# Graph convolution inside a four-layer GNN kernel: where the degree factor and the bias are applied, and where batch norm totals are formed

## What was changed

`ndst` is now made from the full in-degree of an edge's destination: after the forward count two reverse scans and a second exchange over partitions carry the last count of each run back to all its edges. The first pass multiplies the message factor by it before the scan, so that source and destination factors are both in `r_ns`, which the later passes read. The bias becomes a constant, added by one product of 512 columns a chunk ahead of the four weight products. The evacuation is one ScalarE instruction of 512 columns. The nine rows of `r_sq` and their loads are gone. The totals of a pass, its root and its affine pair are formed at the start of the block that follows.

```diff
-                sp.wait_ge(x_a.sem, 4)
-                for r in range(9):
-                    sp.dma_start(linear(r_sq[r]), part[r // 3]).then_inc(stored[0].sem, 16)
-                sp.wait_ge(stored[0].sem, s_base + 16 * 12)
+                sp.wait_ge(stored[0].sem, s_base + 16 * 3)
...
-                link(dve, x_b, dve.scalar_tensor_tensor(out=c_f, in0=q_f, scalar=sml[:, 0, 2:3], in1=c_f,
+                link(dve, dve_link, dve.scalar_tensor_tensor(out=c_f, in0=q_f, scalar=sml[:, 0, 2:3], in1=c_f,
+                                                             op0=ALU.mult, op1=ALU.add))
+
+                link(dve, dve_link, dve.tensor_tensor(e_f, cur, nxt, ALU.not_equal))
+                link(dve, dve_link, dve.tensor_tensor(o_f, cur, nxt, ALU.is_equal))
+                link(dve, dve_link, dve.tensor_tensor(s_f, c_f, e_f, ALU.mult))
+                link(dve, dve_link, dve.tensor_tensor_scan(m_f[:, ::-1], o_f[:, ::-1], s_f[:, ::-1], 0.0,
+                                                           ALU.mult, ALU.add))
+                link(dve, dve_link, dve.tensor_tensor_scan(q_f[:, ::-1], o_f[:, ::-1], z_f[:, ::-1], 1.0,
+                                                           ALU.mult, ALU.add))
+                link(dve, dve_link, dve.tensor_copy(sml[:, 0, 3:4], m_f[:, 0:1]))
+                link(dve, x_b, dve.tensor_copy(sml[:, 0, 4:5], q_f[:, 0:1]))
+                dve.wait_ge(pe_t.sem, 3)
+                link(dve, dve_link, dve.tensor_copy(drow[:, 0:256], ps[0][0:1, 256:512]))
+                link(dve, dve_link, dve.memset(drow[:, 383:384], 0.0))
+                link(dve, x_b, dve.tensor_tensor_scan(drow[:, 256:383][:, ::-1], drow[:, 129:256][:, ::-1],
+                                                      drow[:, 1:128][:, ::-1], 0.0, ALU.mult, ALU.add))
+                dve.wait_ge(pe_t.sem, 4)
+                link(dve, dve_link, dve.tensor_copy(sml[:, 0, 5:6], ps[1][:, 1:2]))
+                link(dve, x_b, dve.scalar_tensor_tensor(out=c_f, in0=q_f, scalar=sml[:, 0, 5:6], in1=m_f,
                                                         op0=ALU.mult, op1=ALU.add))
-
-                link(dve, dve_link, dve.tensor_tensor(e_f, cur, nxt, ALU.not_equal))
                 link(dve, dve_link, dve.tensor_scalar(z_f, cur, float(N), None, ALU.is_lt))
                 link(dve, x_a, dve.tensor_tensor(e_f, e_f, z_f, ALU.mult))
                 dve.wait_ge(act_link.sem, 1)
                 link(dve, x_a, dve.reciprocal(s_f, c_f))
-
-                link(dve, dve_link, dve.tensor_copy(part[0], c_f))
-                link(dve, dve_link, dve.tensor_tensor(c_f, c_f, part[0], ALU.subtract))
-                link(dve, dve_link, dve.tensor_copy(part[1], c_f))
-                link(dve, dve_link, dve.tensor_tensor(c_f, c_f, part[1], ALU.subtract))
-                link(dve, x_a, dve.tensor_copy(part[2], c_f))
...
+        def total_sums(pe):
+
+            pe.wait_ge(sums_out.sem, sums_out.at(1))
+            for q in range(2):
+                for t in range(TPC):
+                    mm = pe.matmul(totals[:, q:q + 1], h2s[:, q, t * P:(t + 1) * P], ones[:, 0:1],
+                                   start=(t == 0), stop=(t == TPC - 1))
+            mm.then_inc(totals_out.sem, 1)
+
+        def total_root(act):
+
+            act.wait_ge(moments_out.sem, moments_out.at(1))
+            act.activation(sml[:, 1, 4:5], sml[:, 1, 3:4], ACT.Sqrt, bias=epsc[:, 0:1]).then_inc(deviation_out.sem, 1)
+            act.wait_ge(affine_out.sem, affine_out.at(1))
+
+        def save_sums(dve):
+
+            dve.tensor_copy(h2s[:, 0, :], ps[6][:])
+            dve.tensor_copy(h2s[:, 1, :], ps[7][:]).then_inc(sums_out.sem, 1)
+
+        def total_affine(dve, l):
+
+            m = sml[:, 1, :]
+            dve.wait_ge(totals_out.sem, totals_out.at(1))
+            link(dve, dve_link, dve.tensor_scalar(m[:, 0:2], totals[:, 0:2], 1.0 / N, None, ALU.mult))
+            link(dve, dve_link, dve.tensor_tensor(m[:, 2:3], m[:, 0:1], m[:, 0:1], ALU.mult))
+            dve.tensor_tensor(m[:, 3:4], m[:, 1:2], m[:, 2:3], ALU.subtract).then_inc(moments_out.sem, 1)
+            dve.wait_ge(deviation_out.sem, deviation_out.at(1))
+            link(dve, dve_link, dve.reciprocal(m[:, 5:6], m[:, 4:5]))
+            link(dve, dve_link, dve.tensor_tensor(aff[:, l, 0:1], m[:, 5:6], w["gamT"][:, l:l + 1], ALU.mult))
+            link(dve, dve_link, dve.tensor_scalar(m[:, 6:7], w["bsT"][:, l:l + 1], 0.0, m[:, 0:1], ALU.max, ALU.add))
+            link(dve, dve_link, dve.tensor_tensor(m[:, 7:8], m[:, 6:7], aff[:, l, 0:1], ALU.mult))
+            dve.tensor_tensor(aff[:, l, 1:2], w["betT"][:, l:l + 1], m[:, 7:8], ALU.subtract).then_inc(affine_out.sem, 1)
+            dve.wait_ge(affine_out.sem, affine_out.at(1))
...
-                            sp.wait_ge(pe_o.sem, pe_o.at(k - 1))
+                            sp.wait_ge(x_b.sem, x_b.at(k - 1))
                             hold(sp, "sp")
-                        sp.dma_start(sq9[:, slot, :], r_sq[:, bass.ds(k * CW, CW)]).then_inc(ld[slot].sem, 16)
...
-                        pe.wait_ge(dve_s.sem, dve_s.at(k + 1))
-                        wait_loads(pe, slot, n, 1)
                         if not early_chunk(k):
                             pe.wait_ge(act_r.sem, act_r.at(k - 1))
+                            hold(pe, "pe")
+                        pe.matmul(tiles(ps[4 + slot][:]), ones9[:], bias9[:, l:l + 1, :].to_broadcast([9, TPC, D]),
+                                  start=True, stop=False, skip_group_check=True)
+                        pe.wait_ge(dve_s.sem, dve_s.at(k + 1))
                         hold(pe, "pe")
                         for t in range(TPC):
-                            pe.matmul(ps[4 + slot][:, t * P:(t + 1) * P], scn[:, slot, t * P:(t + 1) * P],
-                                      gcn_w[:, l, :], start=True, stop=False)
-                            mm = pe.matmul(ps[4 + slot][:, t * P:(t + 1) * P], sq9[:, slot, t * P:(t + 1) * P],
-                                           bias9[:, l, :], start=False, stop=True)
+                            mm = pe.matmul(ps[4 + slot][:, t * P:(t + 1) * P], scn[:, slot, t * P:(t + 1) * P],
+                                           gcn_w[:, l, :], start=False, stop=t == TPC - 1, skip_group_check=True)
                         mm.then_inc(pe_o.sem, 1)
+                    if l:
+                        total_sums(pe)
                     skewed(pe, turn_rows, late)
-                    if radial:
-                        pe.wait_ge(x_j.sem, x_j.at(C))
-                    if l == 0:
-                        pe.wait_ge(x_d.sem, x_d.at(C))
-                    pe.wait_ge(act_e.sem, act_e.at(1))
-                    for q in range(2):
-                        for t in range(TPC):
-                            mm = pe.matmul(totals[:, q:q + 1], acc[:, q * CW + t * P:q * CW + (t + 1) * P],
-                                           ones[:, 0:1], start=(t == 0), stop=(t == TPC - 1))
-                    mm.then_inc(x_f.sem, 1)
...
-                        for t in range(TPC):
-                            op = act.activation(res[:, slot, t, 0:D], ps[4 + slot][:, t * P:(t + 1) * P], ACT.Relu,
-                                                scale=ndst[:, bass.ds(k * TPC + t, 1)])
-                        op.then_inc(act_r.sem, 1)
+                        act.activation(res[:, slot, :, 0:D], tiles(ps[4 + slot][:]), ACT.Relu).then_inc(act_r.sem, 1)
...
-                        dve.tensor_copy(sml[:, slot, 0:TPC], gat[:, c.lap, :, D]).then_inc(x_a.sem, 1)
+                        dve.tensor_tensor(sml[:, slot, 0:TPC], gat[:, c.lap, :, D], ndst[:, bass.ds(k * TPC, TPC)],
+                                          ALU.mult).then_inc(x_a.sem, 1)
+                        dve.tensor_copy(pos2_i[:, bass.ds(k * TPC, TPC)], gat[:, c.lap, :, D + 1])\
+                           .then_inc(x_a.sem, 1)
+                        dve.wait_ge(x_a.sem, x_a.at(3 * k + 1))
+                        hold(dve, "dve")
                         dve.tensor_tensor(tiles(sca[:, slot, :]), gat[:, c.lap, :, 0:D],
-                                          gat[:, c.lap, :, D:D + 1].to_broadcast([P, TPC, D]), ALU.mult)\
-                           .then_inc(x_a.sem, 1)
-                        dve.tensor_copy(pos2_i[:, bass.ds(k * TPC, TPC)], gat[:, c.lap, :, D + 1])\
+                                          sml[:, slot, 0:TPC].unsqueeze(2).to_broadcast([P, TPC, D]), ALU.mult)\
...
+                        save_sums(dve)
+                        dve.wait_ge(sums_out.sem, sums_out.at(1))
                     dve.memset(ps[6][:], 0.0)
                     dve.memset(ps[7][:], 0.0).then_inc(x_h.sem, 1)
+                    if l:
+                        total_affine(dve, l - 1)
                     if l == 0:
                         normed(Chunk(0, 0))
                     skewed(dve, scan, deviate)
                     gather_sums(LAST)
                     dve.wait_ge(pe_s.sem, pe_s.at(C))
```

(67 more changed lines are left out.)

9 lines of the change are left out of this document (3 added, 6 removed).

## The program it belongs to

```python
norm_src = jax.lax.rsqrt(jnp.maximum(deg_out, 1.0))[:, None]
norm_dst = jax.lax.rsqrt(jnp.maximum(deg_in, 1.0))[:, None]
for i in range(4):
    m = h * norm_src
    agg = jax.ops.segment_sum(m[src], dst, num_segments=n)
    h = agg * norm_dst
    h = jax.nn.relu(h @ Ws[i] + bs[i])
    mu = jnp.mean(h, axis=0)
    var = jnp.var(h, axis=0)
    h = (h - mu) * jax.lax.rsqrt(var + 1e-5) * gammas[i] + betas[i]
    h = jax.nn.relu(h)
    xs.append(h)
out = jax.nn.relu(jnp.max(jnp.stack(xs, axis=0), axis=0) @ lin1_w + lin1_b)
```

## Where the time went without the edit

| what | value |
|---|---|
| median of 3 timed runs | 6478.27 us (6473.31 to 6479.79) |
| the profiled execution | 6480.68 us, its span 6479.1 us |
| PE / DVE / POOL / ACT busy over the span | 66% / 75% / 62% / 48% |
| the four GCN passes start at | 1288.2 us (first) to 3020.7 us (fourth) |

### One profiled run, no edit

The page is one execution under the profiler, slowest core; times in us unless marked ns, Lnnn a source line. Parts: engine busy times, 40 slices in busy tenths (PEclk is TensorE's granted clock), DMA queues, the critical chain, the costliest instruction groups (busy, mean ns, idle before and its releaser), DMA issues. The chain is left out here.

```text
span 6479.1 us, 116332 instructions
## 1 busy us (share of the span) xinstructions
PE 4299.1 (66%) x18623; PEld 2880.1 (44%) x18623; DVE 4866.7 (75%) x13184; ACT 3131.8 (48%) x7268; POOL 4019.9 (62%) x3943
## 2 busy tenths in 40 slices
PE   1999100099989997887888788879998677710000
PEld 0777000056656665555555566645554455510000
DVE  3999655488867776887888888878887766647777
ACT  0444333333345554443444677742224888834444
POOL 1776666477766655775765555555553888875554
PEclk9999555555555555555555777789998978755555
DMA  4666799944457876776777889866665666656665
GB/s 128 176 176 173 197 223 203 189 99 102 102 149 195 196 195 165 197 198 162 198 195 185 278 303 303 304 200 197 196 196 139 125 119 120 119 117 180 182 181 160
DMA packets 1122431, 1169.20 MB, mean 180 GB/s; under 512 B 149233, under 2 KB 826965, under 8 KB 1121886
## 3 DMA queue, kind: packets, MB, share of 16 engines
q1 hardware_dynamic: 490756, 613.96, 31.9%
q0 software_dynamic: 169344, 257.55, 22.0%
q10 hardware_dynamic: 462208, 296.52, 14.8%
HBM read 764.54 MB, written 417.01 MB: 182 GB/s over the span
## 5 line engine op out<-in xcount | busy, mean ns | idle before, releaser
L354 POOL DMA_INDIRECT gat<-t_h,pos_i x1176 | 1129.3, 960 | 601.2 <-issue 305.7
L1201 PE MATMUL ps<-gcn_w,scn 128*128 128x128 f32 x3136 | 1186.6, 481 | 116.4 <-DVE scn L1331 106.3
L1201 PEld LDWEIGHTS ps<-gcn_w,scn 128*128 128x128 f32 x3136 | 786.5, 307 | 342.0 <-issue 190.3
L1825 POOL DMA_INDIRECT t_acc<-dev,sidx x392 | 616.4, 1572 | 223.0 <-issue 95.9
L1269 ACT ACTIVATE res<-ps,ndst 128x128 f32<-128x128 f32 x1568 | 448.6, 370 | 510.6 <-PE ps L1203 510.4
L354 POOL DMA_INDIRECT gat<-t_x,dpt_i x392 | 370.1, 944 | 333.2 <-DVE lrg L1565 201.9
L354 POOL DMA_INDIRECT gat<-t_res,endp_i x392 | 369.8, 943 | 327.0 <-ACT ps L2135 227.3
L354 POOL DMA_INDIRECT gat<-t_res,pos_i x392 | 369.8, 943 | 295.1 <-PE ps L1663 168.9
L1331 DVE TENSOR_TENSOR_SCAN scn<-mask,scn,ps 128x512 f32<-128x512 f32 (+1 forms) x388 | 495.5, 1277 | 72.6 <-DVE ps L1327 69.9
L354 POOL DMA_INDIRECT gat<-t_agg,endp_i x392 | 379.8, 969 | 240.1 <-issue 109.4
L354 POOL DMA_INDIRECT gat<-t_x1e,src_i x392 | 401.1, 1023 | 150.6 <-issue 119.2
(11 more groups left out here) (283 smaller groups left out, 10836.3 us busy)
## 6 DMA issues: line engine op xcount, KB each, us to landing
t_h<-res ACTq DMA_DIRECT2D x392, 256.0 KB
lrg<-t_h SPq DMA_DIRECT2D x392, 256.0 KB
t_acc<-zer SPq DMA_DIRECT2D x294, 256.0 KB
brd<-r_ns SPq DMA_DIRECT2D x294, 256.0 KB
lrg<-t_acc SPq DMA_DIRECT2D x294, 256.0 KB
lrg<-e_src SPq DMA_DIRECT2D x196, 256.0 KB
t_res<-dev ACTq DMA_DIRECT2D x196, 256.0 KB
lrg<-t_res SPq DMA_DIRECT2D x196, 256.0 KB
```

The source lines that it names most:

```text
L354: pool.indirect_dma_start(gat[:, c.lap, t, 0:width], None, table, bass.IndirectOffsetOnAxis(ap=index[:, at:at + 1], axis=0))\
L1201: pe.matmul(ps[4 + slot][:, t * P:(t + 1) * P], scn[:, slot, t * P:(t + 1) * P], gcn_w[:, l, :], start=True, stop=False)
L1825: pool.indirect_dma_start(t_acc[lane], bass.IndirectOffsetOnAxis(ap=sidx[:, at:at + 1], axis=0), summed_rows[:, k % RING, t, :], None, com ...
```

## Measured

Change in run time: -2.3%.

The changed kernel takes 6331.39 us (median of 4 runs, 6324.43 to 6339.86) against 6479.03 us of the kernel before on the same chip (6473.31 to 6492.13). The ratio is 0.977, with a 95% interval of 0.9751 to 0.9789: 148 us or 2.3% faster.

A forecast was written before the change was run, and what follows sets the result against it. The prediction took GpSimd's gathers to bound the first pass, TensorE the second, a ring over two chunks the third and fourth; 76 + 39 + 24 = 139 us takes 6478 to about 6340 us, range 6300 to 6395.

The forecast's parts named there:

- Second pass, forecast at 39 us less: Second pass, TensorE 96% busy: four bias products go, one of 512 columns comes, net 0.4 us over 98 chunks, 39 us.
- Third and fourth pass, forecast at 76 us less: Third and fourth pass: a chunk goes from 5.42 to 5.03 us, 0.39 us over 196 chunks, 76 us.
- a ring over two chunks: Third and fourth pass: scan, weight products, evacuation, deviation, next scan but one set the rhythm; about 1.3 us comes off.
- 5.03 us a chunk: Third and fourth pass: expected time of a chunk after the change, down from 5.42 us.
- floor of 4.88 us: Third and fourth pass: GpSimd's busy and issue time, 1129.3 + 305.7 us over 294 chunks, as the next limit.
- First pass, forecast to gain nothing: First pass: GpSimd's gathers, 5.31 us a chunk, are its whole length; VectorE's added factor product must fit below that.
- The rival: VectorE slows first pass 0.3 us a chunk (29 us), other passes gain nothing, slower clock: 6495 us; chance of slower 0.02.
- Borders, forecast at 24 us less: Pass ends: totals overlap the next block's first gather, some 7 us go at three borders, a little at the fourth.
- The preparation of the degree factors: Preparation: gives up nine small stores, gains two scans and an exchange; near zero.

## Review

### Why the prediction came out right, and where it was wrong

The kernel was forecast at 6340 us and took 6331 us. That the total came within 9 us is luck, as its errors nearly offset each other; the reading of what binds each pass held, but that the gathers of the first pass would keep their length did not.

The main cause of the outcome is the order of TensorE's products. Before the change four bfloat16 bias products of nine rows alternated with four float32 weight products, and a tile advanced by 0.94 us, a chunk's products by 3.73 us. Grouped by kind, they take 2.62 us with the same work, at the same granted clock of 0.50. With nothing but this order changed, the kernel before fell from 6486 to 6371 us, 115 of the 148 us of the whole change. And with the alternation put back into the changed kernel, it took 6386 us, and the second pass 592 us instead of 528 us. The short evacuation alone took the kernel before to 6422 us, 65 us less, so the two parts overlap. One product of 512 columns is no better than four of 128: with four ahead of the wait the kernel took 6325 us.

- **Second pass, forecast at 39 us less, measured at 85 us less.** The forecast took TensorE, 96% busy, as the limit and priced four bias products of 128 columns against one of 512 at a net 0.4 us a chunk. The mechanism was right and this term too small: the timeline shows 1.1 us (3.73 to 2.62 us). The bias product's own record of 279 ns was taken for its price. Its effect on the neighbours was not counted: the weight products' records fell from a mean of 481 ns to 424 ns, and the float32 pair of a tile from 0.73 us, start to start, to 0.52 us. Over 98 chunks 1.1 us would be 108 us; the pass gained less because it came down to the gathers' pace, with GpSimd's waits for TensorE falling from 93 to 3 us. With the order alone changed the pass took 561 us, and 35 us of such waits were left. Part of the gain can be the granted clock, 0.63 of full speed instead of 0.58 in the stretches read (its two levels are 0.50, 1.2 GHz, and 1.00, 2.4 GHz): two changed kernels with the alternation put back, one with one evacuation and one with four, took 592.0 us at a clock of 0.57 and 572.6 us at 0.65. From these 19 us for 0.08 the 0.05 would be some 12 us of the 85, an estimate from two single profiles on different chips.
- **Third and fourth pass, forecast at 76 us less, measured at 55 us less.** The forecast had a ring over two chunks (products, evacuation, deviation, next scan but one) as the limit, and GpSimd next behind it. That fits: before, at 539.7 and 542.4 us, GpSimd waited 16 and 23 us for TensorE, and VectorE's first deviation waited 44 us in 500 us for the evacuation. After, GpSimd waits 0 us; in the third pass it is busy or issuing in 482 of 485 us. Either half of the saving suffices: the short evacuation alone (in a kernel that leaves the in-degree factor out of the result) gave 508.8 and 511.7 us, the grouped products alone 512.8 and 509.6 us. Both lengths put back into the changed kernel gave 527.9 and 528.7 us, but by longer gathers (1007 ns against 967 ns in the third pass) and with no waits of GpSimd, so they do not bring the old limit back. What holds the last 12 to 14 us up to the kernel before stays open; the dropped loads cannot be needed for the gain, since both kernels with the loads in them had it. The forecast 5.03 us a chunk was too low, because its floor of 4.88 us was: it booked 305.7 us of issue time to 1176 gathers, 0.26 us each, while 0.304 us lies between two gathers that wait for nothing (119.2 us over 392 gathers). With that, four gathers of 960 ns make 5.06 us, already above the forecast; after the change they take 986 ns, and the floor is 5.15 us.
- **First pass, forecast to gain nothing, measured at 20 us more.** This step failed. "GpSimd's gathers are its whole length" was right, but the length of a gather was treated as fixed. It rose from 1023 to 1081 ns, which over 392 gathers is 23 us. The new order of VectorE's operations, the cast ahead of the large product, made gathers start together with its products that have two SBUF inputs: 88 of 360 within a product's first 0.1 us, at 1.46 us each. With the cast moved back behind the product, and the in-degree factor and its wait kept, a gather took 1025 ns, the pass 526.8 us and the kernel 6298 us; with the old form of the factor altogether, which leaves the in-degree factor out, 518.9 us. The rival had this pass slower by 29 us through VectorE itself getting longer than GpSimd; the direction was right, the way was not. Its total of 6495 us does not follow from its terms: 29 us on top of 6478 us are 6507 us, or 6483 us with the 24 us of the borders taken off.
- **Borders, forecast at 24 us less, measured at 27 us less.** Three of them took 15.4 to 16.2 us before and 8.1 to 9.0 us after; the fourth shrank by 5.6 us. The totals are ready a microsecond before the first gathered rows. The preparation of the degree factors, forecast at near zero, ends 0.5 us earlier.

The sum of the forecast terms was 139 us against 147.7 us in the trace: 46 us too little in the second pass, 21 us too much in the third and fourth, 20 us of loss missed in the first, 3 us too little at the borders.

### What to carry to other kernels

Price a small product on TensorE by the distance between its neighbours' starts with and without it, not by its own record: small bfloat16 products set between float32 ones cost 1.1 us a chunk here, and nothing but their order had to change. Before counting on a gain, list every length in the ring and the next engine's pace: two savings in one ring did not add up, since each alone reached GpSimd's pace. And where gathers set the pace, look at which of VectorE's operations run at the moment they start; a cast moved behind the product next to it changed a whole pass by 21 us.

### What the hardware showed that was not expected

- Alternating nine-row bfloat16 products and 128-row float32 products on TensorE at a granted clock of 0.50: 0.94 us a tile, against 0.52 us for the float32 pair alone and 0.60 us for all four bias products in a row. The sum of the separate prices is 2.62 us a chunk, the alternation took 3.73 us. What in the engine makes the difference no run here shows.
- A gather's instruction on GpSimd that starts while VectorE works on a product with both inputs in SBUF is held up, and the longer the earlier in the product it starts: 1.46 us when it starts in the product's first 0.1 us, 1.17 us when 0.3 to 0.4 us into it, 0.95 us outside any or within 6 ns of its start. The Trainium skill, "SBUF — State Buffer", section "Who interferes with whom", has the rule that a VectorE instruction with two SBUF inputs contends with a GpSimd instruction that reads SBUF; the trace agrees, as the gathers that started outside such products, during scans or sums in PSUM, took 957 ns at most. The page also says that whichever starts first blocks the other. The trace shows only one direction: a product begun 0.31 us into a running gather (1607.61, in the kernel before) took its usual 0.69 us.
- Four evacuations of 128 columns take 0.79 us, and 1.14 us when each reads a scale column from SBUF (285 and 370 ns in the mean); one of 512 columns takes 0.60 us.
